# Window attention: scores made two units ahead of their transposes, normalisation placed between maximum and subtraction

### Which function is being tuned?

```python
x = _ln(x, norm1_w, norm1_b)
xw = windows(x)                                      # (-1, 64, 64)
a, v = _attn_scores(xw, qkv_w, qkv_b)                # q k^T * SCALE, heads of 8
bias = rpb_table[REL_IDX]...                         # (8, 64, 64)
a = jax.nn.softmax(a + bias[None], axis=-1)
out = jnp.einsum('bhnm,bhmd->bhnd', a, v)...
xf = jnp.fft.rfft(xw, axis=-2, norm='ortho')
xf = jnp.concatenate([xf.real, xf.imag], axis=-2)
af, vf = _attn_scores(xf, qkv_w, qkv_b)
af = jax.nn.softmax(af, axis=-1)
outf = jnp.einsum('bhnm,bhmd->bhnd', af, vf)...
xr = jnp.fft.irfft(outf as complex, n=N, axis=-2, norm='ortho')
x = shortcut + (out + xr) @ proj_w.T + proj_b
x = x + mlp(_ln(x, norm2_w, norm2_b))
```

### What was edited?

PE makes the scores of units 0 and 1 of the first strip ahead of the loop. In body u it then makes the scores of the unit after the next, so that they stand in front of the transposes of unit u and need the subtraction of unit u, whose banks they reuse. DVE takes the maximum of the following unit ahead of the normalisation, where there is one, and no longer behind it; the subtraction stays behind both. The helper `following` gives the next unit or nothing at the end.

```diff
@@ -848,12 +848,14 @@
                 const_scores(t)
             pe.wait_ge(bias_split, 6)
             scores(0, 0, 0)
+            scores(0, 0, 1)
 
             def body(s, par):
                 for u in range(UNITS):
-                    after = following(s, par, u)
-                    if after:
-                        scores(*after)
+                    if u < 2:
+                        scores(s, par, u + 2)
+                    elif exists(s, 1):
+                        scores(s + 1, 1 - par, u - 2)
                     if u == 0 and exists(s, -1) and exists(s, 1):
                         const_scores(s + 1)
                     if u == 2 and exists(s, 2):
@@ -972,12 +974,13 @@
             def body(s, par):
                 for u in range(UNITS):
                     after = following(s, par, u)
+                    if after:
+                        maximum(*after)
                     if u == 0 and exists(s, -1):
                         normalize(s - 1, 1 - par, 1)
                     if u == 2:
                         normalize(s, par, 0)
                     if after:
-                        maximum(*after)
                         subtract(after[0], after[2])
                     if u == 2:
                         const_difference(s, par)
```

### What does the profiler show before the change?

The page is one execution under the profiler, slowest core; times in us unless marked ns, Lnnn a source line. Parts: engine busy times, 40 slices in busy tenths (PEclk is TensorE's granted clock), DMA queues, the critical chain, the costliest instruction groups (busy, mean ns, idle before and its releaser), DMA issues. The chain is left out here.

```text
span 769.4 us, 43536 instructions
## 1 busy us (share of the span) xinstructions
PE 675.6 (88%) x17238; PEld 508.3 (66%) x17238; DVE 579.2 (75%) x1480; ACT 484.4 (63%) x1003; POOL 288.4 (37%) x363
## 2 busy tenths in 40 slices
PE   7899995459999999998999999999999898589996
PEld 6566664238777777777777777777777677445453
DVE  1587887517988887888888878888888688677663
ACT  3455553246776777676767676767676574368885
POOL 6345554342343323433343324332433230035443
PEclk9999998558999999999999999999999999989999
DMA  3344554022322322232222222322223222002222
GB/s 97 82 110 110 117 123 90 11 68 52 82 58 62 68 66 56 65 73 61 52 66 65 70 51 64 69 70 52 65 62 70 56 52 51 3 13 50 51 50 57
DMA packets 95989, 49.84 MB, mean 65 GB/s; under 512 B 66152, under 2 KB 94824, under 8 KB 95848
## 3 DMA queue, kind: packets, MB, share of 16 engines
q1 hardware_dynamic: 92776, 44.45, 25.0%
q0 software_dynamic: 3072, 3.20, 2.0%
HBM read 9.81 MB, written 8.42 MB: 24 GB/s over the span
## 5 line engine op out<-in xcount | busy, mean ns | idle before, releaser
L1056 ACT ACTIVATE probs_t<-bank 128x512 f32<-128x512 f32 x256 | 139.0, 594 | 42.2 <-PE bank L816 41.2
L902 DVE TENSOR_TENSOR below_max<-bank,nmax 128x1024 f32<-128x1024 f32 x128 | 156.7, 1224 | 8.4
L816 PE MATMUL bank<-consts_a_sb,below_max 128*128 128x128 f32 x1024 | 139.2, 279 | 19.3 <-DVE below_max L902 17.6
L816 PEld LDWEIGHTS bank<-consts_a_sb,below_max 128*128 128x128 f32 x1024 | 115.2, 143 | 30.6 <-DVE below_max L902 21.1
L886 DVE TENSOR_REDUCE nmax<-bank 128x16 f32<-128x1024 f32 x64 | 78.0, 1219 | 60.0 <-PE bank L803 59.9
L832 PEld LDWEIGHTS bank<-v,probs_t 128*32 128x32 f32 x8192 | 86.3, 111 | 32.4 <-issue 18.9
L832 PE MATMUL bank<-v,probs_t 128*32 128x18 f32 x8192 | 101.0, 187 | 5.0 <-issue 2.8
L692 POOL TENSOR_TENSOR q_parts<-q,q_parts 128x512 f16<-128x512 f32 x32 | 37.0, 1158 | 180.5 <-ACT q_parts L1022 180.5
L890 DVE TENSOR_REDUCE tile_max<-bank 128x16 f32<-128x1024 f32 x64 | 77.8, 1216 | 3.4 <-PE bank L803 3.2
L688 POOL TENSOR_TENSOR tokens_lower<-tokens_c,tokens_upper 128x512 f16<-128x512 f32 x32 | 37.1, 1159 | 105.4 <-ACT tokens_upper L1010 105.2
L803 PEld LDWEIGHTS bank<-k_rows,q_rows 32*64 32x64 f16 x4096 | 43.7, 107 | 32.9 <-issue 30.9
(11 more groups left out here) (136 smaller groups left out, 1388.4 us busy)
## 6 DMA issues: line engine op xcount, KB each, us to landing
k_rows<-k_parts SPq DMA_DIRECT2D x128, 128.0 KB, 2.8
q_rows<-q_parts SPq DMA_DIRECT2D x128, 64.0 KB
x_in<-x_rows SPq DMA_DIRECT2D x32, 128.0 KB, 2.3
x_rows<-x SPq DMA_DIRECT2D x32, 128.0 KB, 2.3
q_rows<-q_parts SPq DMA_DIRECT2D x128, 32.0 KB
out<-y SPq DMA_DIRECT2D x96, 32.0 KB
xw<-x_rows POOLq DMA_DIRECT2D x64, 32.0 KB, 2.3
xw<-x_rows SPq DMA_DIRECT2D x64, 32.0 KB
```

Of the source, the lines that this page charges most:

```text
L816: last = pe.transpose(ps_pt[h2][:, n * 128:(n + 1) * 128], below[:, u % 2, h2, n * 128:(n + 1) * 128], K["ident"])
L902: dve.tensor_tensor(below[:, u % 2, :, :].rearrange("p h (n j) -> p (h n) j", j=N), ps_pair(u), nmax[:, u, :, :].rearrange("p h n -> p (h ...
L1056: act.activation(probs_t[:, u % 2, h2, :], ps_pt[h2], ACT.Exp).then_inc(probs_ready, 1)
```

### How long did it take before?

| | |
|---|---|
| median of 3 runs | 774.27 us |
| profiled execution, its own time | 771.02 us |
| its span | 769.4 us |
| PE busy | 675.6 us (88%) |
| PE weight loads | 508.3 us (66%) |
| DVE busy | 579.2 us (75%) |
| ACT busy | 484.4 us (63%) |
| POOL busy | 288.4 us (37%) |
| granted TensorE clock, mean of the span | 0.957 |
| 500 to 600 us: PE, DVE, ACT busy | 93.15, 84.31, 70.52 us of 100, clock 1.00 |

### What was predicted before the run?

The prediction took a PE-DVE loop as the bound: 15.6 us a strip before, 15.8 us through the residual after. About 0.3 us more over some 30 strips, 8 us, turned 774.3 into 782 us, range 764 to 793.

### What happened to the run time?

New time over old: 1.0379, so slower.

| | before | changed |
|---|---|---|
| median | 775.72 us (4 runs, 772.74 to 781.51) | 805.9 us (4 runs, 803.06 to 808.61) |
| ratio to before, 95% interval | | 1.0379 [1.0304, 1.0454] |
| profiled execution, its own time | 771.02 us | 804.5 us |
| its span | 769.4 us | 802.8 us |
| granted TensorE clock, mean | 0.957 | 0.954 |

The kernel became 3.8% slower.

What follows compares the result with a forecast made beforehand.

Steps and rivals of the forecast that it cites:

- the right sign: Whole kernel: slower, given a chance of 0.55, against 0.23 for within 0.5% and 0.22 for faster.
- The loop before: Kernel before: PE and DVE taking turns from unit 0's scores, DVE 8.1 us plus PE 7.5 us, sum 15.6 us.
- The new loop over the residual: Unit 3's scores wait for unit 1's subtraction, PE up to the projection behind them; 16.1 us, or 15.8 without issue loss.
- PE would now wait at the scores of unit 3: On PE: these scores now wait for DVE's subtraction of unit 1, holding all of PE up to the projection.
- DVE would idle before the residual: On DVE: it idles before the residual instead of before the maximum, about 0.3 us more a strip.
- the wait for the values: On PE: 9.3 us in 26 strips, 0.36 us each, should go as a longer score block stands ahead.
- the one from the residual to the subtraction of unit 1: Term of the new loop on DVE, from the residual to unit 1's transposes: 5.42 us.
- the scores of unit 0 leave the old loop: On PE: made a unit earlier, these scores drop out of the 15.6 us loop between PE and DVE.
- the normalisation between maximum and subtraction hides little: On DVE: the new order gains little, as the subtraction still comes behind both; no size given.
- The prediction's rival: New loop has slack, PE loses waits for subtraction and values, 0.9 us a strip; two thirds gives 757 us; faster: chance 0.22.

### Why was the prediction wrong: the right sign, and a loop left out?

The prediction said: slower, 782 us from 774, by 0.3 us a strip; measured were 805.9 us (ratio 1.0379 [1.0304, 1.0454]) and 1.11 us a strip.

**The main cause of the slowdown is that the spread of queries and keys (the DMAs that copy them into the rows that the scores read) is needed a whole unit earlier.** SyncE issues 12 DMAs one after the other for each strip, 8.6 us in the median, and the last landing comes about 2.7 us behind. The kernel before read the result 3.4 us after the landing in the median strip. The changed kernel puts the scores of the next strip's unit 0 one unit earlier, directly ahead of the queries that feed the next such chain, and so queries, split, issues, landing and scores became a loop of 16.5 us. In 19 of 24 strips its bias product, the first instruction of those scores, started 0.09 us after the last landing. With 4 of the 12 issues left out (from the third strip on the scores then use stale lower halves of the queries), the changed kernel took 775.57 us (1.0012 of before), a gain of 3.5%, though the same cut in the kernel before was worth only 1.0%. With the 4 issues of the keys moved to GpSimd, and all of the computation kept, it took 786.2 us (1.008).

**The loop before was sized rightly.** The prediction summed DVE and PE round the loop of unit 0's scores to 15.6 us; the measured period was 15.43 us. No run changed that loop alone, so that it set the period rests on this agreement.

**The new loop over the residual exists, and its sum was too long.** The prediction said that PE would now wait at the scores of unit 3, that DVE would idle before the residual, and that the wait for the values would go. DVE idled 3.1 us a strip before the residual, and the wait for the values was gone. PE waited (23.0 + 7.8) / 24 = 1.3 us a strip for DVE, but only the 7.8 us at the scores of unit 3; the 23.0 us came ahead of the products with the values, for the normalisation. The loop was put at 15.8 us; with the chain of issues made short the period was 15.57 us. The term that was too long is the one from the residual to the subtraction of unit 1, taken as 5.42 us from a strip of before with a gap for issue on DVE. With 4 issues left out it was 5.08 us in a strip with that gap and 4.61 us (residual at 407.74, scores at 412.35) in one without.

What this loop costs against the kernel before is not settled. Its period is 0.14 us longer (15.57 against 15.43), but with the same 4 issues left out of the kernel before the ratios are 1.0012 and 0.99, which is 1.1%, some 9 us or 0.3 us a strip. So it may account for a part of the slowdown as large as the 8 us forecast; the larger part, about 2.5%, is the chain of issues.

**The step that failed: the moved scores were taken to be free to start.** The prediction said that the scores of unit 0 leave the old loop "since they are made a unit earlier". It asked which engine waits for which, and put the path from the next strip's queries over the 12 issues to these scores at nothing. The trace of before could answer it: in one strip the keys' last issue starts at 422.7 us, the last landing is at 426.38, the reader stands at 429.95, and the change moves it to where the scores of unit 3 stood, at 425.99. That leaves less than nothing, and as the chain begins with queries that stand behind those same scores, what is lost there is lost again in the next strip. In place of a loop of 15.8 us the runs showed this one, of 16.5 us: 4.65 us from the bias product to the first issue, 9.02 for the 12 issues, 2.74 to the last landing and 0.09 to the bias product in one strip. The waits ahead of the bias product summed to 17.2 us in 24 strips, 0.72 us each. With the 0.3 us forecast for the other loop that comes close to the 1.11 us measured, but no run shows that the two add up so: where two loops share an engine, the longer one sets the period. That the sign was right is partly luck, as most of the slowdown came from a loop that the prediction did not have.

**The order on DVE hid more than forecast.** The prediction said that the normalisation between maximum and subtraction hides little. With it there, DVE took 4.55 us from the start of the residual to the end of the subtraction of unit 1 (5.02 with a gap for issue); with DVE's order of before it took 4.77 (5.36), in the kernel before and in the changed kernel alike. The mean difference, 0.28 us a strip, is about what the prediction's 15.8 us were too long by. On the time it made no difference that can be told: with DVE's order of before the changed kernel took 808.32 us (1.0478 [1.0407, 1.0548]), against 805.9 us (1.0379 [1.0304, 1.0454]), as the chain of issues was the longer loop in both. What the order is worth in time with a short chain was not tried.

**The way to end faster was there, but behind the chain of issues.** The prediction's rival said 757 us if PE lost its waits for DVE. With the maximum of unit 1 moved ahead of the residual, into DVE's idle time, the changed kernel took 810.47 us: PE merely waited longer for the landing (33.2 us instead of 17.2), and its bias product started 0.09 us after it in all of 24 strips. With that and the 4 issues left out it took 763.79 us (0.9885 of before).

What stays open: why, by the ratio, the cut of issues is worth 1.0% in the kernel before, when the two profiled spans are the same (769.6 and 769.4 us); what the residual loop costs by itself; and what holds the kernel with GpSimd's issues 0.8% above the kernel before.

### What carries over to other kernels?

When work is moved earlier, list all of its inputs, and for those that come by DMA take the landing (last issue plus time to landing) and not the issue; compare its slack with the distance of the move. If the moved work stands ahead of the producer of its own next input, its chain is a loop, and its length is a bound on the period, however idle each engine looks. With two loops, shortening the shorter one gives nothing: here moving DVE's maximum gave 0 while the chain of 12 issues was long, leaving out 4 of the issues gave 30 us, and the maximum then gave 12 us more.

### What did the runs show of the hardware?

The issues of DMAs on SyncE, not the bytes, were what took the time: 12 of them took 8.2 to 9.9 us a strip (median 8.6), at a median of 0.60 us for the keys' and up to 2.0 us for a single one, while the 16 DMA engines were busy 25% of the time. On GpSimd the keys' DMAs took 0.56 to 0.59 us each to issue, with no long ones, in the one execution that was profiled. What makes the long ones on SyncE is not shown.

A wait that the profile puts down to "issue" can be a wait for a DMA's landing: 16 of the 17 ahead of the bias product bore that name, the bias product started 0.09 us after the last landing in 19 of 24 strips, and all of these waits went when issues were left out.
